# Cross-attention in float32: in odd steps the context behind the fourth unit instead of the second, and eight other tiles in new places

### What is the reference?

```python
q = layer_norm(transpose(x + pos), ln_q_g, ln_q_b)        # 16 x 512 x 256
kv = layer_norm(transpose(ctx + pos), ln_kv_g, ln_kv_b)
Q, K, V = split(q @ Wq), split(kv @ Wk), split(kv @ Wv)   # 16 heads of 16
attn = einsum('bhqd,bhkd->bhqk', Q, K) / sqrt(16)
ctx = einsum('bhqk,bhkd->bhqd', softmax(attn), V)
r = merge(ctx) @ Wo + q
h = layer_norm(r, ffn_ln_g, ffn_ln_b)
out = transpose(gelu(h @ W1 + b1) @ W2 + b2 + r)
```

### What does the change do?

In odd steps the context comes behind the fourth unit (number 3) and no longer behind the second (number 1). In even steps it stays behind the third. Two kinds of tile that stood behind unit 3 of odd steps move to unit 1 of odd steps or to unit 2 of even ones, and one transpose moves from unit (0, 2) to (1, 1). VectorE's own tables (statistics, means, reciprocal) are unchanged, and no instruction is added or left out.

```diff
-    A_AT = {(0, 2): [("v", 0, 3), ("t_out", 1, "k", 0), ("t_out", 1, "k", 1)],
-            (1, 1): [("t_out", 1, "q", 0)], (1, 3): [("t_out", 1, "q", 1)],
+    A_AT = {(0, 2): [("v", 0, 3), ("t_out", 1, "k", 0)],
+            (1, 1): [("t_out", 1, "k", 1), ("t_out", 1, "q", 0)], (1, 3): [("t_out", 1, "q", 1)],
             (2, 2): [("proj", 1, "k", 0)], (3, 1): [("proj", 1, "q", 0)],
             (3, 3): [("proj", 1, "k", 1)], (4, 2): [("proj", 1, "q", 1)],
-            (5, 3): [("t_in", 2, "k", 0)], (6, 2): [("t_in", 2, "k", 1)],
-            (7, 1): [("t_in", 2, "q", 0)], (7, 3): [("t_in", 2, "q", 1)],
-            (13, 3): [("v", 1, 0)], (14, 2): [("v", 1, 1)], (15, 3): [("v", 1, 2)]}
+            (5, 1): [("t_in", 2, "k", 0)], (6, 2): [("t_in", 2, "k", 1)],
+            (7, 1): [("t_in", 2, "q", 0)], (8, 2): [("t_in", 2, "q", 1)],
+            (14, 2): [("v", 1, 0)], (15, 1): [("v", 1, 1)], (15, 3): [("v", 1, 2)]}
     D_AT = {(1, 1): [("max", 0, 1)], (5, 1): [("max", 0, 2)], (9, 1): [("max", 0, 3)], (13, 1): [("max", 1, 0)],
-            (9, 3): [("wo", -1, 0), None], (11, 3): [("wo", -1, 1), None]}
+            (10, 2): [("wo", -1, 0), None], (11, 1): [("wo", -1, 1), None]}
 
     def context_after(s):
-        return 2 if s % 2 == 0 else 1
+        return 2 if s % 2 == 0 else 3
```

### Where does the old version spend its time?

The page is one execution under the profiler, slowest core; times in us unless marked ns, Lnnn a source line. Parts: engine busy times, 40 slices in busy tenths (PEclk is TensorE's granted clock), DMA queues, the critical chain, the costliest instruction groups (busy, mean ns, idle before and its releaser), DMA issues.

```text
span 1266.2 us, 26219 instructions
## 1 busy us (share of the span) xinstructions
PE 1165.1 (92%) x6656; PEld 632.8 (50%) x6656; DVE 932.6 (74%) x1870; ACT 850.5 (67%) x1574; POOL 568.3 (45%) x644
## 2 busy tenths in 40 slices
PE   4789999999999999999999999999999977999998
PEld 3443444444444444444444444444443336788886
DVE  6757687878787878787887878787868825666664
ACT  2156767777777776776767677777776874667664
POOL 5265454555546464646464646474542113222221
PEclk9688999999999999999999999999999988999999
DMA  4717394847585758575766666675748521222221
GB/s 149 133 44 126 77 178 92 161 100 154 108 152 110 153 118 143 132 126 135 120 143 128 132 133 137 116 145 107 122 100 144 137 70 59 100 81 81 84 67 67
DMA packets 77329, 147.77 MB, mean 117 GB/s; under 512 B 17904, under 2 KB 21488, under 8 KB 75248
## 3 DMA queue, kind: packets, MB, share of 16 engines
q1 hardware_dynamic: 72000, 145.27, 54.2%
q10 hardware_dynamic: 5296, 2.11, 0.6%
HBM read 53.49 MB, written 42.47 MB: 76 GB/s over the span
## 4 chain that ended last, share of the span: by engine, by line
PE 65%; SPq 8%; DMA 7%; DVE 7%; ACT 6%; issue 5%; ACTq 1%; POOL 0%; DVEq 0%; POOLq 0%
PE pv_ps L1061 15%; PE a_bank L1050 10%; PE a_bank L999 7%; PE d_bank L1040 6%; SPq L340 5%; ACT probs L657 5%; DMA stacks<-parts 5%; PE a_bank L1118 5%; PE a_bank L1007 4%; PE d_bank L1027 4%; DVE neg_max L782 3%; PE a_bank L988 2%; PE pv_ps L1139 2%; PE a_bank L1123 2%; PE d_bank L1139 2%
## 5 line engine op out<-in xcount | busy, mean ns | idle before, releaser
L782 DVE TENSOR_REDUCE neg_max<-d_bank 128x1 f32<-128x512 f32 x1024 | 651.3, 683 | 190.3 <-PE d_bank L1040 188.9
L657 ACT ACTIVATE probs<-a_bank 128x512 f32<-128x512 f32 x1024 | 547.6, 604 | 192.9 <-PE a_bank L1050 156.2
L1040 PE MATMUL d_bank<-stacks 48*128 48x512 f32 x1024 | 380.4, 465 | 19.1 <-DMA stacks<-parts 12.8
L1050 PE MATMUL a_bank<-stacks 50*128 50x512 f32 x1024 | 354.4, 438 | 4.7 <-DMA stacks<-m_both 4.3
L1061 PE MATMUL pv_ps<-probs,v_ones 128*32 128x512 f32 x2048 | 275.2, 610 | 42.0 <-ACT probs L657 42.0
L1050 PEld LDWEIGHTS a_bank<-stacks 50*128 50x128 f32 x1024 | 163.9, 186 | 160.8 <-ACT probs L657 88.4
L1040 PEld LDWEIGHTS d_bank<-stacks 48*128 48x128 f32 x1024 | 169.4, 188 | 66.1 <-DVE neg_max L782 38.1
L505 POOL CAST ln_parts_k<-ln_k 128x512 fp32r<-128x512 f32 x30 | 18.4, 615 | 216.9 <-PE a_bank L1050 191.7
L1061 PEld LDWEIGHTS pv_ps<-probs,v_ones 128*32 128x32 f32 x2048 | 40.5, 108 | 134.7 <-ACT probs L657 90.6
L527 POOL TENSOR_TENSOR ctx_raw<-ctx_raw,inv_sum 128x512 f32<-128x512 f32 x32 | 40.4, 1284 | 112.0 <-DMA inv_sum<-inv_scratch 112.0
L717 ACT ACTIVATE stacks<-a_bank,b_col 128x512 fp32r<-128x512 f32 x64 | 44.2, 691 | 65.8 <-PE a_bank L1123 65.4
(11 more groups left out here) (111 smaller groups left out, 1594.7 us busy)
## 6 DMA issues: line engine op xcount, KB each, us to landing
stacks<-parts SPq DMA_DIRECT2D x384, 128.0 KB, 4.4
ctx_scratch<-pv_sb SPq DMA_DIRECT2D x128, 128.0 KB, 3.4
kv_in<-in_ctx_dram SPq DMA_DIRECT2D x16, 512.0 KB, 4.9
x_in<-in_x_dram SPq DMA_DIRECT2D x16, 512.0 KB, 4.8
q_scratch<-ln_q SPq DMA_DIRECT2D x16, 512.0 KB, 5.3
ctx_raw<-ctx_scratch SPq DMA_DIRECT2D x32, 256.0 KB
inv_sum<-inv_scratch SPq DMA_DIRECT2D x32, 256.0 KB
q_res<-q_scratch SPq DMA_DIRECT2D x16, 512.0 KB, 5.3
```

The costliest lines, as they stand in the source:

```text
L657: act.activation(probs[:, s % 2, j, :], a_tile("sc", b, s, j)[:, :], ACT.Exp, scale=SCALE).then_inc(a_taken, 1)
L782: dve.tensor_reduce(neg_max[:, g % 2, column(j ^ 1, c):column(j ^ 1, c) + 1], d_tile("mx", b, q, j)[:, :], AX_X, ALU.max, negate=True).the ...
L1040: pe.matmul(ps[:, :], q_rows[:, c * P:(c + 1) * P], k_rows, start=True, stop=True).then_inc(d_made, 1)
L1050: pe.matmul(ps[:, :], k_rows[:, c * P:(c + 1) * P], q_rows, start=True, stop=True).then_inc(a_made, 1)
```

### What were the times without the change?

| | |
|---|---|
| time, median of 3 runs | 1267.65 us (1265.84 to 1268.32) |
| the profiled execution's own time | 1268.0 us |
| its span | 1266.2 us |
| TensorE (PE) busy | 1165.1 us, 92% |
| VectorE (DVE) busy | 932.6 us, 74% |
| ScalarE (ACT) busy | 850.5 us, 67% |
| GpSimd (POOL) busy | 568.3 us, 45% |
| the chain that ended last | PE 65%, SPq 8%, DMA 7%, DVE 7%, ACT 6%, issue 5% |

### What did the forecast say?

TensorE was taken to bound the attention part, only just ahead of VectorE. Costs of 2.2 us against a gain of 1.9 us made 0.3 us a batch, near 5 us in all: 1272 us, range 1247 to 1288.

### Faster or slower?

Change in run time: +3.3%.

The changed kernel takes 1311.41 us (median of 4 runs, 1303.0 to 1315.6) against 1267.88 us before: 43.5 us more, a ratio of 1.0328 with a 95% interval of 1.0287 to 1.0369. It is slower, and the time lies well above the range forecast. By the diff, seven tiles change their place beside the context, not eight: two tiles of the output projection, two value tiles and three transposes.

The account below looks back on a forecast made before the run.

Parts of the forecast that it names:

- The waits for ScalarE go: Contexts of odd steps: their wait for ScalarE, 42.0 us over the kernel, should vanish, 2.6 us in each of 16 batches.
- About 0.7 us of it a batch is not won, as a unit waits for the stack transfer in any case: Steps 5 and 7: about 0.7 us lies ahead of a unit waiting for the stack transfer; gain 1.9 us a batch.
- The transposes of the row maxima, no longer behind a context, cost 0.4 us each in steps 9 and 13: Steps 9 and 13: uncovered transposes wait for row maximum and split, 0.4 us each, 0.8 us a batch.
- The moved tiles cost 1.4 us a batch: Value tile to steps 14 and 15, about 0.8 us; output projection from step 9 to 10 and 11, 0.6 us.
- The sum, 0.3 us a batch or 5 us in all: Whole kernel: 2.2 us of costs against 1.9 us of gain a batch, so 0.3 us, near 5 us in all slower.
- The sign: Whole kernel: a little slower, with chance 0.47 for slower by over 0.2%, against 0.40 for faster by over 0.2%.

### Why was the prediction wrong?

**The main cause.** The granted clock of TensorE falls from 2.4 to 1.2 GHz for about 3.4 us at a time, 17 times between 150 and 970 us in the changed kernel and not once in the kernel before. All falls are in steps 9 and 13 of the 16 steps of a batch entry (a batch, for short). A batch takes 61.8 or 62.0 us without a fall, 63.2 to 63.4 with one and 64.7 to 64.9 with two. What brings them is the new order of TensorE's tiles in these two steps: the context no longer stands in front of the transpose of the row maxima, which now waits in the open for VectorE. With these two transposes moved behind the context, and nothing else changed, the falls went to 2 and the time from 1311.4 to 1280.8 us: 30.6 of the 43.5 us. By which step the order brings the clock down is not shown. It is not simply the waiting: two runs told further down have falls without it.

**The waits for ScalarE go: right.** The wait of the context matmuls for ScalarE's exponentials fell from 42.0 to 1.4 us, as forecast.

**About 0.7 us of it a batch is not won, as a unit waits for the stack transfer in any case: not borne out.** Only 0.4 us a batch stood there before (5.3 us between 150 and 970 us), and 0.2 us in all was left: in the longer batch there was no floor from the transfer any more.

**The transposes of the row maxima, no longer behind a context, cost 0.4 us each in steps 9 and 13: right in kind, a little small.** In step 9 they waited 0.24 to 0.83 us, in step 13 0.70 us in each batch. A third one, in step 5, which the prediction did not price, waited 0.33 us.

**The moved tiles cost 1.4 us a batch: about right.** With the tiles moved and the context left in its old place, a batch at full clock took 62.8 us against 61.1, so 1.7 us. What they cost with the context moved as well was not measured by itself.

**The sum, 0.3 us a batch or 5 us in all: the direction was right, and at full clock it measures 0.7 us a batch, 9 us over 13 batches.** Both costs were somewhat larger than forecast: 1.7 us instead of 1.4 for the moved tiles, and 1.6 us instead of 0.8 for the transposes (20.4 us over 13 batches). So was the gain, with 2.7 us from the contexts (34.5 us over 13 batches) and 0.4 us from the transfer instead of 1.9. These terms leave 0.2 us, and the other 0.5 us a batch is not assigned.

**The step that failed is the one that was left out.** The prediction priced every wait at its own length, at a clock that never changes; what the new order does to the clock was put at nothing, without a reason. The granted clock of the kernel before is 1.00 from 161 to 1015 us, although TensorE waits for 40 us between 150 and 970 us, up to 0.9 us at a time, and that was taken as given. But in the new order a fall of the clock came 17 times, and each cost a batch about 1.5 us. That is 25.5 us of the 34.6 us by which the 13 batches grew. The sign was right and the size was not: 43.5 us against near 5. What the prediction did price accounts for no more than the 9 us by which the batches grew at full clock; the rest of the slowdown came another way.

The Trainium skill, "TensorE: Matmul & The Clock Gate", section "What's actually happening", says that the array's clock is gated by how busy it has been recently, and gives 1.2 and 2.4 GHz as the two states. The traces agree on the two states: windows of 1 us read 1.00 or 0.50, or a mix of both at an edge. The section "HAM oscillation — how this bites in real kernels" tells of the same loss in each round of a loop, there because the engine waits for data between bursts. Here there was no such standstill: in the kernel with the context moved TensorE waited 0.59 us for the split of the maxima and 0.26 us for a row maximum, and was busy for 2.41 of the 3.00 us from 295 to 298 us, ahead of a fall at 298.7 us.

**What stays open.** Why the new order brings the clock down. Waiting is the first thing to suspect, and two runs speak against it as the whole cause. With three repeated matmuls added in the gap of steps 9 and 13 the kernel became faster, 1297.7 us, and had 9 falls, while batches at full clock stayed at 61.8 us. But one of these 9 at the least came with no wait before it: TensorE was busy without a gap from 219 to 229 us, and the clock fell at 229.1 us. Five repeats in place of three left the kernel at 1300.6 us with 7 falls. With the tiles moved out of steps 9 and 13 but the context in its old place, so that no transpose waited, there still were 7 falls (1300.9 us). So the tiles moved out of these steps have a part in it; how large it is, and what about them matters, was not measured. Nor does a fall come in every batch with the same work: the batch from 218.7 to 280.4 us of the changed kernel has none. And the remaining 11 to 13 us of the kernel with the transposes put behind the context were not traced to a single tile; 0.5 us a batch of them are there at full clock.

### What carries over to other kernels?

A long tile in front of one that waits for another engine is a cover, and moving it away costs the wait and, as here, may bring falls of the clock that cost more than the wait. So before and after a change of order, list the stretches in which TensorE's granted clock is below 1.00 and compare the length of a round with and without one; a mean busy share (92% and 93% here) shows nothing of it. Where two tables fix an order together, one alone is no estimate of its share: here the context alone cost 10%, the tables alone 2.4%, and both together 3.3%.

### What did the hardware show that I had not expected?

The clock fell behind a stretch in which TensorE was busy for 2.41 of 3.00 us, with waits of 0.59 and 0.26 us; with matmuls added in that gap it fell behind 10 us without any wait, from 219 to 229 us. With the same instructions it falls in some batches and not in others. The kernel before, with 40.0 us of waits between 150 and 970 us, has no fall there. Each single fall lasted about 3.4 us and cost about 1.5 us, less than half of its length, presumably because VectorE would have held TensorE back for part of it in any case (argued, not measured). VectorE's two small operations on the maxima (128 x 16 each) take 0.17 us each in most places of every kernel, but 0.50 us each in one place of the kernel with the context alone moved, and up to 1.21 us in the kernel before. No run shows why.
